# Twelve chunk buffers, one-hots made tile by tile, and a re-ordered ssp output in a graph network layer

## The chip, the cores and the metric

The kernel runs on one core of one Trainium2 chip. The time is the device time of one execution in microseconds (us), and lower is better. The kernel before takes 2761.88 us, the median of three runs that lie between 2760.01 and 2765.35 us.

## The reference

The reference is one layer of a graph network with 12500 nodes of 128 features and 212500 directed edges (`src`, `dst`), sorted by `dst`. Each edge has 20 radial values and one weight.

```python
def ssp(x):
    return jax.nn.softplus(x) - jnp.log(2.0).astype(x.dtype)
h = x @ W_in
Wij = ssp(f_ij[:, 0, :] @ W_f1 + b_f1) @ W_f2 + b_f2
x_ij = h[idx_j] * Wij * f_ij_cutoff                 # idx_j = dst (sorted)
agg = jax.ops.segment_sum(x_ij, idx_i, num_segments=n_atoms)   # idx_i = src (unsorted)
out = ssp(agg @ W_o1 + b_o1) @ W_o2 + b_o2
...
x = _layernorm(x + out, axis=-1)
```

So a row of `h` is gathered by the sorted index, multiplied with a filter that is computed per edge, and the products are summed by the unsorted index.

## The kernel before

**Tiles and groups.** A tile is 128 edges, a group is 4 tiles (512 edges), and there are 416 groups. The engines are TensorE (PE in the profile), VectorE (DVE), ScalarE (ACT), GpSimd (POOL) and SyncE (SP, which issues most loads). Each runs its own program, written out by hand in steps of one group, and they meet only at semaphores; what stands in a step, and in which order, is the order in which the functions are called in `edge_step` of that engine. `over_edges` makes loops of 6 steps out of these, with steps written out between them.

**What happens to a group.** PE computes the filter's first product (`filter_in`, L618); ACT and DVE make ssp of it (L771, L779, L787, L996); PE makes the second product (`filter_out`, L651 and L653); a one-hot from DVE (`pick_step`, L987) lets PE pick the rows of `h` (L641), which ACT scales by the weight (L797). DVE multiplies both into a ring of 3 group buffers (`msg_step`, L1008). Since the sums go by the unsorted index, the rows are first sorted coarsely: DVE computes for every edge a slot in DRAM, by counting per block of 128 nodes (`rank_step`, L1019 and L1022, once per tile; `slot_step`, L1031), and POOL scatters the four tiles of the group to those slots, row by row (`scatter`, L485).

**Chunks.** A chunk is 512 slots whose edges all belong to one block of 128 nodes. There are 716 of them, in three regions that become readable after groups 168, 300 and 416. SP loads a chunk (`load_chunk`, L395 to L409, 264 KB, with the node number in column 128 of each row), DVE makes its one-hots, 4 tiles of 128 x 128 (`hot_step`, L1033 to L1045), PE multiplies (`add_chunk`, 4 products of 128 x 128, L666), and DVE adds the result into the sums `agg_t`, which lie feature by node in SBUF (`sum_step`, L1071). There are 6 chunk buffers: the load of chunk k waits until the products of chunk k - 6 are done (L405). There are 4 one-hot buffers: L1040 waits for the products of chunk k - 4 (L1039).

**Four stages.** (1) Groups 0 to 167 without chunks. (2) Groups 168 to 415 with 2 chunks per step. (3) Steps with 2 chunks and no group. (4) Steps with 2 chunks, and in every second step one of the 25 batches of 512 nodes is finished: PE L682, ACT L816 to L822, DVE L1146 (ssp), PE L692 and L694 (product with `W_o2`), DVE L1157 (residual) and L1161 to L1184 (mean, variance and Newton steps), ACT L845, and POOL stores the batch (L528). Within a step DVE goes in this order (L1188 to L1204): first one-hot of the next step, two sums, second one-hot, residual and normalisation, output ssp.

**Buffers.** Nearly all of these lie in one `arena`, so that the tile is named `arena` in the profile. `gath` serves only a second path, for index ranges that are too wide, which these inputs don't take.

## Time and profile before

| | |
|---|---|
| median of three runs | 2761.88 us |
| the profiled execution | 2757.57 us |
| its span in the trace | 2755.7 us |
| PE, PE weight loads busy | 2113.9 us (77%), 1716.7 us (62%) |
| DVE busy | 2342.4 us (85%) |
| ACT busy | 1445.9 us (52%) |
| POOL busy | 1705.3 us (62%) |
| granted TensorE clock, mean | 0.944 |
| DMA moved | 435.20 MB, mean 158 GB/s |

Busy time is the union of an engine's instructions over the span, so instructions that overlap by their ends count once; the mean duration of a group times its count is therefore more than its busy time. The profiled execution took 1.9 us more than its span, for what lies before the first and behind the last instruction.

### The profile page before, as it was taken

What the parts mean: (1) busy time and instruction counts of PE and PEld (TensorE: products, weight loads), DVE (VectorE), ACT (ScalarE), POOL (GpSimd) and SP (SyncE); (2) the same over time, 40 slices, a digit from 0 to 9 for tenths busy, and PEclk for the clock granted to TensorE, in tenths of its full rate; (3) what the DMA queues carried; (4) which work ended last, traced back from release to release, by engine and by line L of the source; (5) the groups of instructions that cost most, each with busy time, mean ns of one, the idle gap of its engine ahead of it and who ended that gap; (6) DMA issues with size and microseconds to landing.
All of it is one profiled execution on the core that took longest, in us unless ns stands there. A gap on an engine that the chain in (4) does not pass through costs nothing.

```text
span 2755.7 us, 73574 instructions
## 1 busy us (share of the span) xinstructions
PE 2113.9 (77%) x16068; PEld 1716.7 (62%) x16068; DVE 2342.4 (85%) x8639; ACT 1445.9 (52%) x3604; POOL 1705.3 (62%) x1720
## 2 busy tenths in 40 slices
PE   4666677666666768888888888888888888777886
PEld 4544455444444557777777777777777777666775
DVE  6687777777777779999999999999999999766886
ACT  1556666666666655555555555555555555000454
POOL 4177777777777767777777777777777777200000
PEclk9788888988888889999999999999999999999998
DMA  4623333332333356666666666666766666677664
GB/s 150 215 86 99 98 96 94 98 98 92 97 98 97 94 149 187 187 190 187 188 188 189 187 188 193 194 187 186 190 188 187 187 189 177 173 191 196 194 199 133
DMA packets 237858, 435.20 MB, mean 158 GB/s; under 512 B 48844, under 2 KB 76436, under 8 KB 237668
## 3 DMA queue, kind: packets, MB, share of 16 engines
q1 hardware_dynamic: 179776, 309.51, 43.0%
q0 software_dynamic: 56256, 120.64, 12.1%
q10 hardware_dynamic: 1739, 4.09, 0.4%
q8 instruction: 31, 0.51, 0.1%
q14 instruction: 56, 0.45, 0.1%
HBM read 303.95 MB, written 130.09 MB: 158 GB/s over the span
## 4 chain that ended last, share of the span: by engine, by line
DVE 34%; issue 28%; POOL 16%; PE 8%; DMA 7%; DVEq 5%; ACT 1%; SPq 0%; POOLq 0%; ACTq 0%
POOL slots L485 16%; DVE rank_all L1019 8%; DVE arena L996 6%; DVE next_slot L1022 5%; DVE agg_t L1071 4%; PE ps L666 3%; DMA arena<-slots 3%; DVE arena L1040 3%; DMA slots<-arena,row_idx 3%; DVE arena L1008 2%; DVE row_idx L1031 1%; PE ps L694 1%; DVE pick_bits L987 1%; DVEq L1040 1%; DVEq L1056 1%
## 5 line engine op out<-in xcount | busy, mean ns | idle before, releaser
L485 POOL DMA_INDIRECT slots<-arena,row_idx x1664 | 1661.9, 999 | 640.6 <-issue 511.2
L666 PE MATMUL ps<-arena 128*128 128x128 f32 x5728 | 779.6, 282 | 274.1 <-DVE agg_t L1071 274.1
L666 PEld LDWEIGHTS ps<-arena 128*128 128x128 f32 x5728 | 689.0, 192 | 343.7 <-DVE arena L1040 264.8
L797 ACT ACTIVATE arena<-ps,cut_sb 128x128 f32<-128x128 f32 x1664 | 475.6, 368 | 407.7 <-PE ps L641 403.3
L1019 DVE SCALAR_TENSOR_TENSOR rank_all<-ramp_sb,hi_f,next_slot 128x104 f32<-128x104 f32 x1664 | 536.8, 323 | 64.0 <-DVE row_idx L1031 30.3
L1040 DVE SCALAR_TENSOR_TENSOR arena<-arena,block_low,ramp_sb 128x512 f32<-128x512 f32 x716 | 535.6, 748 | 57.4 <-DMA arena<-slots 50.0
L1022 DVE SCALAR_TENSOR_TENSOR next_slot<-ramp_sb,hi_f,next_slot 128x104 f32<-128x104 f32 x1664 | 540.1, 325 | 0.2
L653 PEld LDWEIGHTS ps<-w_f_sb,arena 128*128 128x128 f32 x3328 | 475.3, 206 | 53.7 <-issue 14.7
L653 PE MATMUL ps<-w_f_sb,arena 128*128 128x128 f32 x3328 | 475.6, 290 | 0.0
L618 PE MATMUL ps<-rbf_in,w_f_sb 128*128 128x512 f32 x832 | 467.0, 645 | 6.9 <-DMA rbf_in<-rbf_t 6.9
L651 PE MATMUL ps<-bias,ones 128*128 128x512 bf16 x416 | 168.4, 405 | 288.7 <-DVE arena L996 288.7
L651 PEld LDWEIGHTS ps<-bias,ones 128*128 128x128 bf16 x416 | 40.8, 98 | 546.2 <-DVE arena L996 474.0
L641 PE MATMUL ps<-h_win,pick_bits 128*128 128x128 bf16 x4992 | 380.1, 231 | 0.0
L641 PEld LDWEIGHTS ps<-h_win,pick_bits 128*128 128x128 bf16 x4992 | 346.0, 105 | 8.8 <-DMA h_win<-h_parts 1.4
L771 ACT ACTIVATE arena<-ps 128x512 f32<-128x512 f32 x416 | 251.4, 604 | 164.7 <-PE ps L618 164.7
L996 DVE SCALAR_TENSOR_TENSOR arena<-ps,arena 128x512 f32<-128x512 f32 x416 | 286.7, 689 | 43.9 <-ACT arena L787 42.9
L787 ACT ACTIVATE arena<-arena,half_sb 128x512 f32<-128x512 f32 x416 | 300.2, 722 | 13.5
L1008 DVE TENSOR_TENSOR arena<-ps,arena 128x512 f32<-128x512 f32 x416 | 284.8, 685 | 10.6 <-PE ps L653 10.1
L779 ACT ACTIVATE arena<-arena 128x512 f32<-128x512 f32 x416 | 262.3, 630 | 13.3
L808 ACT COPY arena<-src_f 128x4 f32 (+1 forms) x416 | 78.4, 188 | 328.7 <-DMA slots<-arena,row_idx 328.4
L528 POOL DMA_DIRECT2D out<-rbf_in x25 | 13.6, 545 | 372.6 <-ACT rbf_in L845 372.6
L1071 DVE TENSOR_TENSOR agg_t<-agg_t,ps 128x128 f32 x716 | 202.7, 283 | 45.0 <-DVE agg_t L1071 22.9
(109 smaller groups left out, 1121.0 us busy)
## 6 DMA issues: line engine op xcount, KB each, us to landing
arena<-slots SPq DMA_DIRECT2D x716, 264.0 KB
dst_rep_bits<-dst SPq DMA_DIRECT2D x208, 256.0 KB
slots<-arena,row_idx POOLq DMA_INDIRECT x1664
h_win<-h_parts SPq DMA_DIRECT2D x208, 96.0 KB
rbf_in<-rbf_t SPq DMA_DIRECT2D x208, 84.0 KB
h_parts<-agg_t SPq DMA_DIRECT2D x25, 384.0 KB, 3.4
x_in<-x_cols SPq DMA_DIRECT2D x25, 256.0 KB, 4.0
x_in<-x_rows SPq DMA_DIRECT2D x25, 256.0 KB, 3.7
```

The costliest lines, as they stand in the source:

```text
L485: nc.gpsimd.indirect_dma_start(out=slots, out_offset=bass.IndirectOffsetOnAxis(ap=row_idx[:, c % RING, q:q + 1].bitcast(u32), axis=0), in_ ...
L618: nc.tensor.matmul(ps_z[:, c % 2, :], w_f1_sb[:, :], rbf_in[:, section_slot(c), half * GROUP:(half + 1) * GROUP], start=True, stop=True).t ...
L641: last = nc.tensor.matmul(ps_h[:, c % 2, q * FEAT:(q + 1) * FEAT], lhs, rhs, start=(t == 0), stop=(t == PARTS - 1))
L653: last = nc.tensor.matmul(ps_w[:, c % 2, q * FEAT:(q + 1) * FEAT], act1[:, c % 2, q * P:(q + 1) * P], w_f2_sb[:, :], start=False, stop=(q ...
L666: last = nc.tensor.matmul(ps_c[:, turn(c, r, 2), 0:P], chunk[:, turn(c, r, CHUNK_BUFS), t, 0:FEAT], one_hot[:, turn(c, r, ONE_HOTS), t, :] ...
L797: last = nc.scalar.activation(h_cut[:, c % 2, q, :], ps_h[:, c % 2, q * FEAT:(q + 1) * FEAT], ACT.Copy, scale=cut_sb[:, ds(group(i, c) * T ...
L996: nc.vector.scalar_tensor_tensor(out=act1[:, c % 2, :], in0=ps_z[:, c % 2, :], scalar=0.0, in1=yz[:, c % 2, :], op0=ALU.max, op1=ALU.add). ...
L1008: nc.vector.tensor_tensor(ring[:, c % RING, :, 0:FEAT], ps_w[:, c % 2, :].rearrange("p (q f) -> p q f", q=4), h_cut[:, c % 2, :, :], ALU.m ...
L1019: nc.vector.scalar_tensor_tensor(out=rank_all[:, :], in0=ramp_sb[:, 0:BLOCKS], scalar=hi_f[:, ds(tile, 1)], in1=next_slot[:, region(i, c), ...
L1022: nc.vector.scalar_tensor_tensor(out=next_slot[:, region(i, c), :], in0=ramp_sb[:, 0:BLOCKS], scalar=hi_f[:, ds(tile, 1)], in1=next_slot[: ...
L1040: nc.vector.scalar_tensor_tensor(out=one_hot[:, turn(c, r, ONE_HOTS), :, :], in0=chunk[:, slot, :, FEAT].unsqueeze(2).to_broadcast([P, TIL ...
L1071: nc.vector.tensor_tensor(agg_t[:, ds(col, P)], agg_t[:, ds(col, P)], ps_c[:, turn(c, r, 2), 0:P], ALU.add).then_inc(sum_done, 1)
```

## The change

Four things change.

1. `CHUNK_BUFS` goes from 6 to 12: the load of chunk k waits for the products of chunk k - 12. Room for them comes from a larger arena (15088 in place of 13488 columns), from another layout, and from `gath`, which now lies in `x_in`. `res` now lies over `h_cut` and `ring`. SP waits once, ahead of the first load of the output stage, until all picks are done.
2. `hot_step` makes its one-hot with four instructions of 128 x 128, each a `tensor_scalar` with two scalars per partition (the block's start and the slot's node number, `ramp + start == node`), in place of one `scalar_tensor_tensor` of 128 x 512 with one such scalar and two tensors (`node - start == ramp`).
3. The output's ssp writes its 512 columns with a step of 128 values, so that neighbours in the input land 128 values apart.
4. In exchange the product with `W_o2` reads its 128 columns of `act1` side by side; before, it read every fourth value.

```diff
-CHUNK_BUFS, ONE_HOTS = 6, 4
+CHUNK_BUFS, ONE_HOTS = 12, 4
...
-        ARENA = 13488
+        ARENA = 15088
...
-        h_cut = arena[:, 8 * GROUP:10 * GROUP].rearrange("p (s q f) -> p s q f", s=2, q=TILES_PER_GROUP)
-        tail_of = 10 * GROUP
-        gath = arena[:, tail_of:tail_of + 1536].bitcast(bf16).rearrange(
+        one_hot = arena[:, 8 * GROUP:8 * GROUP + 2048].rearrange("p (s t f) -> p s t f", s=ONE_HOTS, t=TILES_PER_GROUP)
+        chunk = arena[:, 8 * GROUP + 2048:8 * GROUP + 8384].rearrange(
+            "p (s t f) -> p s t f", s=CHUNK_BUFS, t=TILES_PER_GROUP)
+        late = 8 * GROUP + 8384
+        h_cut = arena[:, late:late + 2 * GROUP].rearrange("p (s q f) -> p s q f", s=2, q=TILES_PER_GROUP)
+        ring = arena[:, late + 2 * GROUP:late + 2608].rearrange("p (s q f) -> p s q f", s=RING, q=TILES_PER_GROUP)
+
+        x_in = sb("x_in", [P, NODE_SLOTS, BATCH], f32)
+        gath = x_in[:, 0:3, :].rearrange("p s e -> p (s e)").bitcast(bf16).rearrange(
             "p (s q f) -> p s q f", s=2, q=TILES_PER_GROUP)
...
-        res = arena[:, 8 * GROUP:12 * GROUP].rearrange("p (s k f) -> p s k f", s=NODE_SLOTS, k=4)
+        res = arena[:, late:late + 4 * GROUP].rearrange("p (s k f) -> p s k f", s=NODE_SLOTS, k=4)
...
+                    if out_batch(i, c, 4) == 0:
+                        sp.wait_ge(hg_done, GROUPS)
                     res_load(0, out_batch(i, c, 4))
...
-                                            act1[:, slot, :].rearrange("f (p k) -> f k p", k=4)[:, k, :], w_o2_sb[:, :],
+                                            act1[:, slot, k * P:(k + 1) * P], w_o2_sb[:, :],
...
-                nc.vector.scalar_tensor_tensor(
-                    out=one_hot[:, turn(c, r, ONE_HOTS), :, :],
-                    in0=chunk[:, slot, :, FEAT].unsqueeze(2).to_broadcast([P, TILES_PER_GROUP, P]),
-                    scalar=block_low[:, ds(k, 1)],
-                    in1=ramp_sb[:, 0:P].unsqueeze(1).to_broadcast([P, TILES_PER_GROUP, P]),
-                    op0=ALU.subtract, op1=ALU.is_equal).then_inc(hot_done, 1)
+                for t in range(TILES_PER_GROUP):
+                    last = nc.vector.tensor_scalar(one_hot[:, turn(c, r, ONE_HOTS), t, :], ramp_sb[:, 0:P],
+                                                   block_low[:, ds(k, 1)], chunk[:, slot, t, FEAT:FEAT + 1],
+                                                   ALU.add, ALU.is_equal)
+                last.then_inc(hot_done, 1)
...
-                nc.vector.scalar_tensor_tensor(out=act1[:, slot, :], in0=ps_w[:, slot, :], scalar=0.0,
-                                               in1=yz[:, slot, :], op0=ALU.max, op1=ALU.add).then_inc(ssp2_done, 1)
+                nc.vector.scalar_tensor_tensor(out=act1[:, slot, :].rearrange("f (k p) -> f p k", k=4),
+                                               in0=ps_w[:, slot, :].rearrange("f (p k) -> f p k", k=4), scalar=0.0,
+                                               in1=yz[:, slot, :].rearrange("f (p k) -> f p k", k=4),
+                                               op0=ALU.max, op1=ALU.add).then_inc(ssp2_done, 1)
```

The queue of DVE in the loop of stage 2, from one pick to the ssp that follows the second one-hot. ISA and REGISTER_ALU are waits and address arithmetic. Before:

```order
L987 TENSOR_SCALAR pick_bits<-dst_rep_bits,base_lane 128x512
L1008 TENSOR_TENSOR arena<-ps,arena 128x4x128
L1016 REGISTER_ALU
L1019 ISA
L1019 SCALAR_TENSOR_TENSOR rank_all,slot_f<-ramp_sb,hi_f,next_slot 128x104
L1022 SCALAR_TENSOR_TENSOR next_slot<-ramp_sb,hi_f,next_slot 128x104
L1040 ISA
L1040 SCALAR_TENSOR_TENSOR arena<-arena,block_low,ramp_sb 128x512
L993 REGISTER_ALU
L996 SCALAR_TENSOR_TENSOR arena<-ps,arena 128x512
```

And of the changed kernel, at the same place; its line numbers are its own (L1042 is the one-hot, L997 the ssp):

```order
L988 TENSOR_SCALAR pick_bits<-dst_rep_bits,base_lane 128x512
L1009 TENSOR_TENSOR arena<-ps,arena 128x4x128
L1017 REGISTER_ALU
L1020 ISA
L1020 SCALAR_TENSOR_TENSOR rank_all,slot_f<-ramp_sb,hi_f,next_slot 128x104
L1023 SCALAR_TENSOR_TENSOR next_slot<-ramp_sb,hi_f,next_slot 128x104
L1042 ISA
L1042 TENSOR_SCALAR arena<-ramp_sb,block_low,arena 128x128 x4
L994 REGISTER_ALU
L997 SCALAR_TENSOR_TENSOR arena<-ps,arena 128x512
```

Nothing has changed its place: where one instruction of 512 columns stood, four of 128 stand, with one wait ahead of the first.

The queue of DVE in stage 4, the stretch between two normalisations, before:

```order
L1184 SCALAR_TENSOR_TENSOR rstd<-mean_var,rstd 128x4
L1040 SCALAR_TENSOR_TENSOR arena<-arena,block_low,ramp_sb 128x512
L1056 TENSOR_LOAD sum_col
L1071 ISA
L1071 TENSOR_TENSOR agg_t<-agg_t,ps 128x128
L1071 ISA
L1071 TENSOR_TENSOR agg_t<-agg_t,ps 128x128
L1040 SCALAR_TENSOR_TENSOR arena<-arena,block_low,ramp_sb 128x512
L1146 SCALAR_TENSOR_TENSOR arena<-ps,arena 128x512
L1040 SCALAR_TENSOR_TENSOR arena<-arena,block_low,ramp_sb 128x512
```

And now:

```order
L1186 SCALAR_TENSOR_TENSOR rstd<-mean_var,rstd 128x4
L1042 TENSOR_SCALAR arena<-ramp_sb,block_low,arena 128x128 x4
L1056 TENSOR_LOAD sum_col
L1071 ISA
L1071 TENSOR_TENSOR agg_t<-agg_t,ps 128x128
L1071 ISA
L1071 TENSOR_TENSOR agg_t<-agg_t,ps 128x128
L1042 TENSOR_SCALAR arena<-ramp_sb,block_low,arena 128x128 x4
L1146 SCALAR_TENSOR_TENSOR arena<-ps,arena 128x128x4
L1042 TENSOR_SCALAR arena<-ramp_sb,block_low,arena 128x128 x4
```

Here too only the one-hots have another form, and the ssp of L1146 walks its operands in 128 groups of 4.

## Rows read from the trace of the kernel before

**Rows 1.** Stages 2, 3, 4: length, busy PE, PEld, DVE, ACT, POOL; PEclk, DMA share, GB/s.

```profile
1009.00:2355.00 1346.00, 1156.16 (x9564) 965.94 (x9563) 1301.88 (x4895) 781.23 (x1959) 988.19 (x981) 1.00 0.68 188
2370.00:2545.00 175.00, 125.37 (x988) 115.23 (x987) 120.32 (x248) 0.00 (x0) 0.00 (x0) 1.00 0.72 191
2565.00:2725.00 160.00, 134.67 (x865) 117.72 (x865) 137.84 (x457) 75.45 (x174) 10.36 (x19) 1.00 0.69 198
```

**Rows 2.** The same stretches, DVE L1040 (the one-hots) alone.

```profile
1009.00:2355.00 1346.00, 366.30 (x490) 1.00 0.68 188
2370.00:2545.00 175.00, 92.25 (x124) 1.00 0.72 191
2545.00:2725.00 180.00, 66.96 (x91) 1.00 0.69 198
```

**Rows 3.** DVE in order of time in stage 2: start, duration, instruction.

```profile
1500.45 0.33 DVE L1022 SCALAR_TENSOR_TENSOR next_slot<-ramp_sb,hi_f,next_slot 128x104 f32<-128x104 f32 x1
1500.69 0.75 DVE L1040 SCALAR_TENSOR_TENSOR arena<-arena,block_low,ramp_sb 128x512 f32<-128x512 f32 x1
1501.36 0.69 DVE L996 SCALAR_TENSOR_TENSOR arena<-ps,arena 128x512 f32<-128x512 f32 x1
1501.96 0.32 DVE L1019 SCALAR_TENSOR_TENSOR rank_all<-ramp_sb,hi_f,next_slot 128x104 f32<-128x104 f32 x1
...
1506.04 0.75 DVE L1040 SCALAR_TENSOR_TENSOR arena<-arena,block_low,ramp_sb 128x512 f32<-128x512 f32 x1
```

**Rows 4.** Groups by form: busy us, mean ns of one, idle before.

```profile
L1040 DVE SCALAR_TENSOR_TENSOR arena<-arena,block_low,ramp_sb 128x512 f32<-128x512 f32 x716 | 535.6, 748 | 57.4 <-DMA arena<-slots 50.0 <-PE ps L666 6.1 <-issue 0.4
L996 DVE SCALAR_TENSOR_TENSOR arena<-ps,arena 128x512 f32<-128x512 f32 x416 | 286.7, 689 | 43.9 <-ACT arena L787 42.9
L869 DVE TENSOR_SCALAR arena<-arena 128x1920 int32<-128x1920 int32 x1 | 1.2, 1160 | 4.8 <-DMA arena<-src_turned 4.8
L1089 DVE TENSOR_SCALAR agg_t<-ramp_sb,block_f 104x216 f32<-104x216 f32 x1 | 0.3, 327 | 0.0
L787 ACT ACTIVATE arena<-arena,half_sb 128x512 f32<-128x512 f32 x416 | 300.2, 722 | 13.5
L779 ACT ACTIVATE arena<-arena 128x512 f32<-128x512 f32 x416 | 262.3, 630 | 13.3
L835 ACT ACTIVATE rstd<-rstd 128x4 f32<-128x4 f32 x25 | 5.1, 206 | 0.8
L845 ACT ACTIVATE rbf_in<-arena,rstd 128x128 f32<-128x128 f32 x100 | 40.8, 479 | 0.6 <-DVE rstd L1184 0.6
```

**Rows 5.** All instructions of L987: ns min/median/max; then POOL in stage 2, in order of time.

```profile
L987 DVE TENSOR_SCALAR pick_bits<-dst_rep_bits,base_lane x416: 340/349/574, 117.6 to 2344.8; 128x512 bf16<-128x512 int16 x139
...
1502.58 0.96 POOL L485 DMA_INDIRECT slots<-arena,row_idx  x1 [0.30 <-issue]
1503.84 0.96 POOL L485 DMA_INDIRECT slots<-arena,row_idx  x1 [0.30 <-issue]
```

**Rows 6.** SP's queue in stage 3 (2390 to 2500): issues and DMA, then its waits.

```profile
arena<-slots SPq DMA_DIRECT2D x77, 264.0 KB
...
SPq L406 <- PE ps L666: 10.9, 25, 0.9
```

**Rows 7.** DVE in stage 3, in order of time; idle before it in brackets.

```profile
2443.01 0.75 DVE L1040 SCALAR_TENSOR_TENSOR arena<-arena,block_low,ramp_sb 128x512 f32<-128x512 f32 x1
2443.95 0.75 DVE L1040 SCALAR_TENSOR_TENSOR arena<-arena,block_low,ramp_sb 128x512 f32<-128x512 f32 x1 [0.18 <-PE ps L666]
2445.32 0.75 DVE L1040 SCALAR_TENSOR_TENSOR arena<-arena,block_low,ramp_sb 128x512 f32<-128x512 f32 x1
```

**Rows 8.** The wait for L694 in stage 4, and the weight loads and products of L694 and L653.

```profile
DVE arena L1157 <- PE ps L694: 9.2, 20, 1.6
...
L694 PEld LDWEIGHTS ps<-w_o_sb,arena 128*128 128x128 f32 x200 | 48.6, 326 | 0.6 <-issue 0.3
L653 PEld LDWEIGHTS ps<-w_f_sb,arena 128*128 128x128 f32 x3328 | 475.3, 206 | 53.7 <-issue 14.7
```

More of the change, by code:

```diff
@@ L177, in gnn_program @@
                             for k in range(4))
-        h_cut = arena[:, 8 * GROUP:10 * GROUP].rearrange("p (s q f) -> p s q f", s=2, q=TILES_PER_GROUP)
-        tail_of = 10 * GROUP
-        gath = arena[:, tail_of:tail_of + 1536].bitcast(bf16).rearrange(
-            "p (s q f) -> p s q f", s=2, q=TILES_PER_GROUP)
-        chunk = arena[:, tail_of + 1536:tail_of + 4704].rearrange(
-            "p (s t f) -> p s t f", s=CHUNK_BUFS, t=TILES_PER_GROUP)
-        one_hot = arena[:, tail_of + 4704:tail_of + 6752].rearrange(
-            "p (s t f) -> p s t f", s=ONE_HOTS, t=TILES_PER_GROUP)
-        ring = arena[:, tail_of + 6784:tail_of + 8368].rearrange(
-            "p (s q f) -> p s q f", s=RING, q=TILES_PER_GROUP)
-        x_in = sb("x_in", [P, NODE_SLOTS, BATCH], f32)
+        one_hot = arena[:, 8 * GROUP:8 * GROUP + 2048].rearrange("p (s t f) -> p s t f", s=ONE_HOTS, t=TILES_PER_GROUP)
[6 more added lines that the diff above has]
+        gath = x_in[:, 0:3, :].rearrange("p s e -> p (s e)").bitcast(bf16).rearrange(
+            "p (s q f) -> p s q f", s=2, q=TILES_PER_GROUP)
         h_out = agg_t[:, 6144:9216].bitcast(bf16).rearrange("p (s k t f) -> p s k t f", s=NODE_SLOTS, k=4, t=PARTS)
```

## The prediction

> **What bounds the kernel now.** I read the busy time by stage first, because the mean of 85% for DVE hides stages with different limits. In stage 2 DVE is busy for 1301.88 of 1346 us, or 97%, with PE at 86% and POOL at 73% [rows 1]. The order of time shows the same: each instruction of DVE starts before the one ahead of it has ended, and a step takes 1506.04 - 1500.69 = 5.35 us [rows 3]. So each nanosecond more or less of DVE in stage 2 is on the path, down to the point where POOL takes over: its transfers follow each other every 1503.84 - 1502.58 = 1.26 us, four in a step, 5.04 us [rows 5]. In stage 3 DVE is busy for 120.32 of 175 us and PE for 125.37 [rows 1]; neither is the bound. There the loads are: 50.0 us of the idle time ahead of the one-hots ended with a chunk that landed [rows 4]. SP issued 77 chunks in 110 us and waited for a free buffer for only 10.9 us of it [rows 6], so its own work of reading an address and issuing is (110 - 10.9) / 77 = 1.29 us per chunk, of the 175 / 124 = 1.41 us that a chunk takes [rows 2]. In stage 4 DVE is at 86% and PE at 84% [rows 1], in a chain over both; there DVE waits 9.2 us in all for the last product [rows 8]. Stage 1 has no chunks and no part of the change.
>
> **What a one-hot costs now and then.** Now it is 748 ns long, and the next instruction starts 1501.36 - 1500.69 = 0.67 us after it [rows 3, 4]. This distance from start to start is what counts, since the ends overlap by 0.08 us.
>
> Then it is four `tensor_scalar` of 128 columns. No row has one with two scalars per partition, so I build it from three parts.
>
> - *Columns.* L1022 and L1040 are of one form, with 104 and 512 columns: (0.67 - 0.24) / 408 = 1.05 ns per column [rows 3]. `tensor_scalar` is about twice as fast: L869 without a scalar per partition took 1160 ns for 1920 columns, L1089 with one 327 ns for 216; with the 59 ns that such a scalar costs (next part), (1160 + 59 - 327) / 1704 = 0.52 ns per column [rows 4]. For 128 columns that is 0.067 us.
> - *The start, with one scalar per partition.* L1022 holds the next start for 0.24 us, less 104 columns, 0.131. L1040: 0.67 less 512 columns, 0.135 [rows 3]. L1089: 327 ns less 216 x 0.52 and less the overlap, 0.135 [rows 4]. I take 0.133.
> - *The second scalar.* On DVE the first costs 748 - 689 = 59 ns in duration (L1040 against L996, which has none) and 0.67 - 0.60 = 0.07 us from start to start [rows 3, 4]. Whether a second costs the same again shows only on ACT. One scalar adds 722 - 630 = 92 ns there. Columns cost (630 - 206) / 508 = 0.83 ns, so the form of 128 without a scalar would be 206 + 124 x 0.83 = 309 ns; L845 with two takes 479, so two add 170 ns, twice as much [rows 4]. By that nearest row I take 0.065 us for the second, with bounds 0 and 0.09.
>
> Sum: 0.067 + 0.133 + 0.065 = 0.265 us per tile, 1.06 us per chunk, against 0.67: **0.39 us more per chunk**. Bounds: 0.80 us (+0.13) if the second scalar is free; 4 x (0.133 + 0.133 + 0.065) = 1.32 us (+0.65) if the form with two scalars runs at 1.04 ns per column.
>
> **Stage 2.** 490 one-hots [rows 2] x 0.39 = **+191 us**. At 97% busy nothing hides it. A step becomes 6.13 us, so POOL (5.04) and PE (86% of 5.35 is 4.6) only get more slack. The twelve buffers bring nothing here: inside stage 2 DVE runs without a gap [rows 1, 3], so no load is late. Beyond that, SP issues the chunks in one queue with the groups' own loads, which wait for PE, so that it can't run far ahead however many chunk buffers are free.
>
> **Stage 3.** 62 steps of 2.82 us. Where no load is late, DVE needs in a step, from second one-hot to second one-hot, 2445.32 - 2443.01 - 0.18 = 2.13 us [rows 7]. Plus 0.78 that is 2.91 us. SP needs 2 x 1.29 = 2.58. With twelve buffers its wait for a buffer goes and loads run ahead, but DVE is the late one now: 62 x (2.91 - 2.82) = **+6 us**. What the buffers bring is eaten by the one-hots.
>
> **Stage 4.** 91 one-hots [rows 2] x 0.39 = +35 us, DVE being nearly continuous. The product with `W_o2` gets faster: its weight loads take 326 ns when they read every fourth value, and 206 ns in L653 where they read side by side [rows 8]. That is up to 8 x 0.12 = 1 us per batch, but DVE waits only 9.2 us in all for it [rows 8], so -9 us. Sum **+26 us**. The strided write of the ssp (25 instructions) has no row. Its bounds are 0 and, if each value paid what a value pays in L694's load, (326 - 206) / 128 = 0.94 ns, 512 x 0.94 = 0.48 us each, +12 us in all. I take 0, since DVE's 1.04 ns per value already exceed that price, and keep 12 for the range. On reads the loads of L694 agree with a rule of the Trainium skill (SBUF — State Buffer, "Door 1: The DMA port swizzle"): SBUF has lines of 16 bytes, and a pattern that goes to a new line with each value pays. By that rule the write pays too, which is the upper bound.
>
> **Sum.** 191 + 6 + 26 = +223 us. Profiled: 2757.6 + 223 = 2981 us; the median of the runs before is 4.3 us above the profiled execution, so **2985 us**. SP's added wait costs nothing, the picks having ended before stage 3; the new layout changes no instruction's form.
>
> **The rivals.**
>
> 1. *The second scalar is free.* +0.13 per chunk: 490 x 0.13 = +64. In stage 3 DVE needs 2.39 us, SP's 2.58 is the bound, and the buffers free it of its waits: 62 x (2.58 - 2.82) = -15. Stage 4: 91 x 0.13 - 9 = +3. Total +52, 2814 us. For it: one instruction might fetch both at once. Against: ACT doesn't.
> 2. *One column per 1.04 ns.* +0.65: 490 x 0.65 = 319, stage 3 62 x (2.13 + 1.30 - 2.82) = 38, stage 4 91 x 0.65 - 9 = 50, total +407, 3169 us. Against it: L1089 would need 225 ns for its columns and have 102 left for a start that takes 215 elsewhere (748 less 533).
> 3. *Faster: the starts hide behind each other.* Four equal instructions in a row, with no wait between, might fetch scalars while the one ahead streams. A tile would then hold DVE for 0.067 plus the start without scalars, 0.067 (L996: 0.60 less 512 columns), 0.134 us, a chunk 0.54, or -0.13. Stage 2: -64 (POOL's pace allows no more than 0.31 x 245 = 76). Stage 3 -15, stage 4 -12 - 9. Total -100, 2662 us. It decides as soon as a tile holds DVE for less than 0.67 / 4 = 0.167 us. Against: L1022, whose scalar is the one that L1019 has just read, still holds 0.24 us [rows 3]. The Trainium skill has a rule by which it would go this way (VectorE: DVE Perf Modes, "The TRN2 errata"): 58 cycles plus the columns over the mode's rate for an instruction from SBUF to SBUF. By it a tile is 122 cycles, an estimate of 0.127 us. The trace disagrees for instructions with a scalar, whose start alone is 0.133 us here.
> 4. *POOL and DVE block each other.* L987, a fast `tensor_scalar` in use, has a median of 349 ns and a maximum of 574 [rows 5]: now and then it is held for 0.225 us. There will be eight more such instructions per step. If a quarter of them were held that long, 0.056 x 8 x 245 = +110 us on top, 3095 us. Against: the median of 349 lies 9 ns above the minimum, so few are held. The Trainium skill names a cause (SBUF — State Buffer, "Who interferes with whom"): a DVE instruction in a fast mode and GpSimd take one shared port in turn.
>
> **How the numbers follow.** The forecast has 60% (2955 to 3025), rival 1 20%, rival 4 8%, rival 2 6%, rival 3 4%, and 2% goes to gains of the buffers that make up for the rest. A measurement of this kernel can tell about 0.2% (5.5 us) from no change. Faster 5%, same 2%, slower 93%. The range goes from rival 1 with some room, 2800, to the forecast with the strided write and a third of rival 4, 3045; it leaves out some 17%.
>
> **What would show it.** In the groups by form, 2864 one-hot tiles near 345 ns long (67 of columns, 215 and 65 of start); rival 1 says near 280, rival 2 near 410. In the order of time they start 0.265 us apart. Stage 2 should take about 1537 us with DVE at 97%. In stage 3 DVE should no longer wait for loads. L694's weight loads should be near 206 ns and the wait of L1157 gone. The prediction is wrong if tiles start less than 0.21 us apart, or if stage 2 has gaps on DVE that end with POOL or PE.

## The result, and the profile of the changed kernel

The changed kernel takes 3036.43 us (median of 4 runs, 3034.92 to 3037.16), the kernel before 2760.95 us in the same comparison (4 runs, 2753.83 to 2765.35). The ratio is 1.1000, with a 95% interval of 1.0976 to 1.1024: 275 us slower. The forecast was 2985 us. Direction and range were right, but one term of the sum was missing, and it is worth more than the 51 us between forecast and result: a tile that was priced a little too high made up for part of it.

Its profiled execution took 3034.92 us, with a span of 3033.1 us; before they were 2757.57 and 2755.7. The spans differ by 277.4 us.

**Where the time went.** I compared the start of three instructions that both programs have. The last addition of a chunk (L1071) before DVE waits for the third region's first chunk starts at 2610.0 us instead of 2359.9, so 250 us are lost by there. The first statistics of stage 4 start at 2813.2 instead of 2559.6: stage 3 adds 3.5. The last ones start at 3019.4 instead of 2742.0: stage 4 adds 24. Forecast were 191, 6 and 26.

The windows of the changed kernel, laid out as in [rows 1] (length, busy PE, PEld, DVE, ACT, POOL; granted clock, DMA share, GB/s), for stages 2, 3 and 4:

```profile
1009.00:2605.00 1596.00, 1207.47 (x9452) 990.60 (x9574) 1490.24 (x6380) 778.54 (x1961) 963.22 (x983) 0.96 0.55 159
2625.00:2768.00 143.00, 101.50 (x801) 93.21 (x802) 130.29 (x502) 0.00 (x0) 0.00 (x0) 1.00 0.73 197
2813.00:3010.00 197.00, 140.49 (x925) 119.46 (x937) 178.79 (x738) 81.48 (x188) 11.30 (x20) 0.95 0.55 158
```

In stage 2 DVE is busy for 1490.24 of 1596 us, or 93%, where it was 97%. A slower instruction on an engine that is the bound should raise its share, not lower it. So something beside the one-hots has come in. In stage 3 DVE is now at 91% where it was at 69% [rows 1]. The granted clock was 1.00 in all three stages before; it is 0.96 in stage 2 and 0.95 in stage 4 now.

**The one-hots** are as forecast. DVE in order of time in stage 2, to be read beside [rows 3], and then all tiles (ns minimum/median/maximum):

```profile
1604.24 0.32 DVE L1023 SCALAR_TENSOR_TENSOR next_slot<-ramp_sb,hi_f,next_slot 128x104 f32<-128x104 f32 x1
1604.48 1.10 DVE L1042 TENSOR_SCALAR arena<-ramp_sb,block_low,arena 128x128 f32<-128x128 f32 x4
1605.51 0.68 DVE L997 SCALAR_TENSOR_TENSOR arena<-ps,arena 128x512 f32<-128x512 f32 x1
...
L1042 DVE TENSOR_SCALAR arena<-ramp_sb,block_low,arena x2864: 315/340/551, 998.4 to 3001.8; 128x128 f32<-128x128 f32 x191
```

Four tiles hold DVE for 1605.51 - 1604.48 = 1.03 us, 0.257 us each (forecast 0.265). A chunk costs 1.03 - 0.67 = 0.36 us more. The tiles are 350 ns long in the mean, 340 in the median (forecast near 345).

**The gaps.** The part of stage 2 in which the unrolled loop of DVE runs over the groups 168 to 299 I call its first part (1025 to 1893 us), the loop over the groups 300 to 415 its second (1893 to 2604 us). Both loops do six steps in a pass, with the same work. DVE's groups of the rank (busy us, mean ns | idle before, by what ended it), first in the kernel before (the same first part, 1024 to 1723 us):

```profile
L1019 DVE SCALAR_TENSOR_TENSOR rank_all<-ramp_sb,hi_f,next_slot 128x104 f32<-128x104 f32 x509 | 164.3, 323 | 15.0 <-DVE row_idx L1031 9.8
```

and in the changed kernel, first part and second part:

```profile
L1020 DVE SCALAR_TENSOR_TENSOR rank_all<-ramp_sb,hi_f,next_slot 128x104 f32<-128x104 f32 x511 | 162.2, 317 | 84.3 <-issue 71.6 <-DVE row_idx L1032 8.1
...
L1020 DVE SCALAR_TENSOR_TENSOR rank_all<-ramp_sb,hi_f,next_slot 128x104 f32<-128x104 f32 x458 | 145.3, 317 | 13.7 <-DVE row_idx L1032 8.6
```

In the first part 71.6 us of idle time on DVE ended with "issue", which is time in which the engine waited for nothing that the profile shows. It is 19 gaps of 3.8 us, one in each pass of the loop, always at the same place. Two of them in order of time, one pass apart; then the DMA queue that brings instructions to the engines (packets, MB), in that one pass, in the whole kernel before, and in the whole changed kernel, a fence for each:

```profile
1116.26 0.33 DVE L1020 SCALAR_TENSOR_TENSOR rank_all<-ramp_sb,hi_f,next_slot 128x104 f32<-128x104 f32 x1 [3.85 <-issue]
1157.74 0.33 DVE L1020 SCALAR_TENSOR_TENSOR rank_all<-ramp_sb,hi_f,next_slot 128x104 f32<-128x104 f32 x1 [3.85 <-issue]
```
```profile
q14 instruction: 5, 0.04, 0.3%
```
```profile
q14 instruction: 56, 0.45, 0.1%
```
```profile
q14 instruction: 154, 1.26, 0.1%
```

In a pass with a gap 5 packets of 8192 bytes of code come in. The kernel before fetched 56 such packets in all, the changed one 154. The changed code is longer: DVE's loop has 298 instructions in a pass where it had 263. So the reading to be tested is that DVE stands still in each pass because its code is fetched again.

The trace also shows where in the pass it stands still: right behind the branch that leads back to the loop's start. DVE's own queue (DVEq) at the first of the two gaps, the branch and the loop's first instruction:

```profile
L320 DVEq COMPARE_BRANCH  x1: 72/72/72, 1112.3 to 1112.3; - x1
L320 DVEq FUSED_REGOPS  x1: 74/74/74, 1115.9 to 1115.9; - x1
```

In the kernel before, the same instruction comes 0.2 us behind the branch (1127.0 and 1127.2). The gaps also pull down TensorE's granted clock. PE is nearly idle in them (busy for 1.05 of the 4 us from 1112 to 1116), and behind this one the clock is at its lower level, 1.2 GHz: 0.50 from 1117 to 1123 us, 1.00 again from 1124 on.

**The rest.** The ssp with the strided write (to be read beside L694's loads and the wait of L1157 in [rows 8]; the lines are now L695 and L1159), in the changed kernel and, first, in the kernel before:

```profile
L1146 DVE SCALAR_TENSOR_TENSOR arena<-ps,arena 128x512 f32<-128x512 f32 x25 | 17.1, 686 | 3.1 <-ACT arena L822 3.1
```
```profile
L1146 DVE SCALAR_TENSOR_TENSOR arena<-ps,arena 128x512 f32<-128x512 f32 x25 | 26.2, 1047 | 2.4 <-ACT arena L823 2.3
L1159 DVE TENSOR_TENSOR arena<-ps,x_in 128x512 f32<-128x512 f32 x25 | 17.0, 682 | 0.9 <-PE ps L695 0.9
L695 PEld LDWEIGHTS ps<-w_o_sb,arena 128*128 128x128 f32 x200 | 27.9, 201 | 1.6 <-issue 0.3
```

The write costs 1047 - 686 = 361 ns, 25 times, 9 us. The weight loads fell from 326 to 201 ns and the wait from 9.2 to 0.9 us. No idle time of DVE ends with POOL. POOL waits for DVE instead, where its transfers followed each other without such a wait in [rows 5]:

```profile
1604.94 0.96 POOL L486 DMA_INDIRECT slots<-arena,row_idx  x1 [1.27 <-DVE arena L1009]
```

In stage 3 (2650 to 2780 us) no instruction of DVE waits for a chunk any more. The waits of that stretch, the engine that waits, for what, us in total, times, longest:

```profile
PE ps L667 <- DVE agg_t L1071: 38.2, 46, 1.0
PEld ps L667 <- DVE arena L1042: 36.2, 38, 1.0
```

PE waits for DVE's one-hots and additions: DVE is the late one there, as the forecast had it.

### The profile page after: what moved, and what is told of

Its sections match the earlier page's. It is cut to its first block, busy times and chain, and to the rows that moved or that the text cites. A ratio compares the mean times of both kernels' runs of the same rounds, so it can differ in the third digit from the quotient of the medians.

```text
span 3033.1 us, 75748 instructions
## 1 busy us (share of the span) xinstructions
PE 2137.7 (70%) x15872; PEld 1728.0 (57%) x16068; DVE 2604.8 (86%) x10787; ACT 1441.5 (48%) x3604; POOL 1680.5 (55%) x1720
## 4 chain that ended last, share of the span: by engine, by line
DVE 47%; issue 23%; POOL 12%; DVEq 5%; PE 5%; DMA 5%; ACT 1%; POOLq 0%; ACTq 0%; SPq 0%
DVE arena L1042 19%; POOL slots L486 12%; DVE rank_all L1020 7%; DVE arena L997 5%; DVE next_slot L1023 5%; DMA slots<-arena,row_idx 4%; PE ps L667 3%; DVE agg_t L1071 3%; DVE arena L1009 3%; DVE row_idx L1032 1%; DVEq L1056 1%; DVEq L1042 1%; DVE pick_bits L988 1%; DVEq L1017 1%; DVEq L1071 1%
## 5 line engine op out<-in xcount | busy, mean ns | idle before, releaser
L486 POOL DMA_INDIRECT slots<-arena,row_idx x1664 | 1637.1, 984 | 914.8 <-DVE arena L1009 461.7
L667 PE MATMUL ps<-arena 128*128 128x128 f32 x5728 | 819.0, 292 | 477.8 <-DVE agg_t L1071 477.4
L667 PEld LDWEIGHTS ps<-arena 128*128 128x128 f32 x5728 | 725.3, 201 | 547.6 <-DVE arena L1042 401.2
L1042 DVE TENSOR_SCALAR arena<-ramp_sb,block_low,arena 128x128 f32<-128x128 f32 x2864 | 815.6, 350 | 18.2 <-DMA arena<-slots 17.3
L1020 DVE SCALAR_TENSOR_TENSOR rank_all<-ramp_sb,hi_f,next_slot 128x104 f32<-128x104 f32 x1664 | 530.5, 319 | 133.5 <-issue 71.6
L642 PE MATMUL ps<-h_win,pick_bits 128*128 128x128 bf16 x4992 | 397.2, 237 | 0.0
L642 PEld LDWEIGHTS ps<-h_win,pick_bits 128*128 128x128 bf16 x4992 | 362.4, 108 | 9.9 <-DMA h_win<-h_parts 1.3
L997 DVE SCALAR_TENSOR_TENSOR arena<-ps,arena 128x512 f32<-128x512 f32 x416 | 283.9, 682 | 43.7 <-ACT arena L788 42.8
L652 PE MATMUL ps<-bias,ones 128*128 128x512 bf16 x236 | 95.8, 406 | 196.4 <-DVE arena L997 195.7
L1071 DVE TENSOR_TENSOR agg_t<-agg_t,ps 128x128 f32 x716 | 200.7, 280 | 34.7 <-DVE agg_t L1071 22.2
```

Source lines behind the costliest of these rows:

```text
L486: nc.gpsimd.indirect_dma_start(out=slots, out_offset=bass.IndirectOffsetOnAxis(ap=row_idx[:, c % RING, q:q + 1].bitcast(u32), axis=0), in_ ...
L642: last = nc.tensor.matmul(ps_h[:, c % 2, q * FEAT:(q + 1) * FEAT], lhs, rhs, start=(t == 0), stop=(t == PARTS - 1))
L667: last = nc.tensor.matmul(ps_c[:, turn(c, r, 2), 0:P], chunk[:, turn(c, r, CHUNK_BUFS), t, 0:FEAT], one_hot[:, turn(c, r, ONE_HOTS), t, :] ...
L997: nc.vector.scalar_tensor_tensor(out=act1[:, c % 2, :], in0=ps_z[:, c % 2, :], scalar=0.0, in1=yz[:, c % 2, :], op0=ALU.max, op1=ALU.add). ...
L1020: nc.vector.scalar_tensor_tensor(out=rank_all[:, :], in0=ramp_sb[:, 0:BLOCKS], scalar=hi_f[:, ds(tile, 1)], in1=next_slot[:, region(i, c), ...
L1042: last = nc.vector.tensor_scalar(one_hot[:, turn(c, r, ONE_HOTS), t, :], ramp_sb[:, 0:P], block_low[:, ds(k, 1)], chunk[:, slot, t, FEAT:F ...
```

## The experiments

Two theories stood against each other for what the forecast lacked. *A*: the gaps come from the place and length of DVE's code. *B*: they come from what the tiles do, the `tensor_scalar` instructions or the changed order of waits around them. Runs 1, 2, 4 and 5 shared one measurement of the kernel before, 2761.01 us; for runs 3 and 8 it was 2759.51, for runs 6, 7 and 9 2761.51.

### 1. The kernel before with a longer loop

```diff
                     op0=ALU.subtract, op1=ALU.is_equal).then_inc(hot_done, 1)
+                for _ in range(6):
+                    dve.wait_ge(prep_done, PREP_STEPS)
```

> The kernel before, with three wait instructions that are already fulfilled behind each one-hot, so that DVE's code is as long as with the tiles and each loop stands where it stands there (the loop of stage 2's first part has 275 instructions in place of 239 and starts at the 917th instruction). The one-hot is the old one. Theory A (the gaps of 3.7 us once per loop in the changed kernel are code that is fetched again because the loop straddles one block too many): the gaps appear here too, about 20 of 3.7 us between 1060 and 1710 us, some 75 us more, near 2836 us, with some 160 instruction fetches in place of 68. Theory B (the gaps come from the tiles themselves, by the shared port or the scalars): no gaps, 2761 us and up to 10 for the waits. Theory C (only length counts, not place): gaps in both loops of stage 2, 38 of them, near 2900 us.

Measured: 2872.53 us (2867.63 to 2878.85), ratio 1.0411, interval 1.0393 to 1.0429. The old one-hot is still there, and the added waits are for something long done. The six waits become three instructions, the loop 299 long. First part of stage 2 (1023 to 1808 us), and one of the gaps:

```profile
L1019 DVE SCALAR_TENSOR_TENSOR rank_all<-ramp_sb,hi_f,next_slot 128x104 f32<-128x104 f32 x509 | 162.6, 319 | 85.4 <-issue 74.2 <-DVE row_idx L1031 6.7
...
1064.78 0.33 DVE L1019 SCALAR_TENSOR_TENSOR rank_all<-ramp_sb,hi_f,next_slot 128x104 f32<-128x104 f32 x1 [3.89 <-issue]
```

19 gaps of 3.8 us at the same place, and again 154 packets of code. So the gaps need no `tensor_scalar`; A stands. Of the 111 us, 86 lie in the first part (785 us for 699), 73 of them in the gaps. The rest is 13 in the first part, 5 in the second, 7 in stage 3 and 12 in stage 4 (194.9 us for 182.4), some 37 in all. I take it for the price of the waits themselves; no run has the waits without the gaps.

### 2. The changed kernel with its code shifted by 44 instructions

```diff
             nc.vector.memset(ones_f[:, :], 1.0).then_inc(prep_done, 1)
+            for _ in range(88):
+                dve.wait_ge(prep_done, 1)
```

> The changed kernel with 44 wait instructions that are already fulfilled at the start of DVE's program, so that every later loop stands 44 instructions further on; nothing else differs. Theory A (place of the loop): the gaps of 3.7 us are gone, 75 us less, near 2960 us, instruction fetches back to some 70. Theory B (tiles) and theory C (length of the loop): still 3036 us with the same gaps.

Measured: 3060.50 us (3056.02 to 3065.88), ratio 1.1078, interval 1.1060 to 1.1097: slower than the changed kernel, where 2960 was expected. The rank's groups, first part (1031 to 1823) and second part (1823 to 2635):

```profile
L1022 DVE SCALAR_TENSOR_TENSOR rank_all<-ramp_sb,hi_f,next_slot 128x104 f32<-128x104 f32 x511 | 162.1, 317 | 15.3 <-DVE row_idx L1034 9.8
...
L1022 DVE SCALAR_TENSOR_TENSOR rank_all<-ramp_sb,hi_f,next_slot 128x104 f32<-128x104 f32 x458 | 145.6, 318 | 109.2 <-issue 103.6 <-DVE row_idx L1034 0.5
```

The gaps have left the first part and come up in the second: 17 of 6.1 us each. DVE's own queue shows two standstills in each: about 3.5 us behind the branch, then the loop's first instruction (L320), then 2.3 us more before the second one (L1021). One pass:

```profile
L320 DVEq COMPARE_BRANCH  x1: 72/72/72, 1936.7 to 1936.7; - x1
L320 DVEq FUSED_REGOPS  x1: 74/74/74, 1940.4 to 1940.4; - x1
...
L1021 DVEq ALU_OP  x1: 40/40/40, 1942.8 to 1942.8; - x1
```

What I had missed is that the shift moves both loops. The number was wrong and the theory the stronger for it: the work of both parts is untouched, and only the place of the code decides which loop pays.

### 3. The changed kernel shifted by 80 instructions

I chose the shift such that neither loop stands where one had shown gaps.

```diff
+            for _ in range(160):
+                dve.wait_ge(prep_done, 1)
```

> The changed kernel with 80 fulfilled wait instructions at the start of DVE's program in place of the 44 of the shifted kernel, whose gaps had moved from the first loop of stage 2 to the second. Counted with the accumulator reads, a loop of 298 instructions showed gaps where it began at place 41 or 67 of a stretch of 256, and none at 23, 24 or 85. Here the two loops begin at places 121 and 103. Theory (code is fetched again where the loop covers three stretches of 256): no gaps in either loop, some 75 fetches less, step 6.19 us in both, near 2958 us. Rival (a shift only moves the gaps about, one of the loops always has them): 3035 to 3060 us.

Measured: 2962.65 us (2958.05 to 2967.46), ratio 1.0734, interval 1.0714 to 1.0754 (before: 2759.51). Its rows: stage 2 in one window, then the rank in the first part (1032 to 1825) and the second (1825 to 2536), then the code fetched:

```profile
1009.00:2536.00 1527.00, 1181.45 (x9479) 959.29 (x9603) 1494.29 (x6407) 780.19 (x1964) 968.73 (x987) 0.99 0.57 167
...
L1022 DVE SCALAR_TENSOR_TENSOR rank_all<-ramp_sb,hi_f,next_slot 128x104 f32<-128x104 f32 x511 | 162.1, 317 | 15.3 <-DVE row_idx L1034 9.6
...
L1022 DVE SCALAR_TENSOR_TENSOR rank_all<-ramp_sb,hi_f,next_slot 128x104 f32<-128x104 f32 x458 | 145.4, 317 | 13.7 <-DVE row_idx L1034 8.6
...
q14 instruction: 60, 0.49, 0.1%
```

No gap in either part, 60 packets of code in place of 154, and 80 instructions more than the changed kernel, yet it is 74 us faster. DVE is busy for 98% of stage 2, and the granted clock is back at 0.99. In this execution stage 2 begins some 7 us later than in that of the changed kernel (the first addition of a chunk at 1017.8 us for 1010.6; run 7, without added waits, has it at 1015.8), so the stage itself takes near 1520 of the window's 1527 us. This is the changed kernel without the missing term.

**Where the loops stood.** Counted in the program of each kernel from the first instruction of DVE, modulo 256 (the block size of the rule below), the loops began at these places. A count of the instructions in the traces puts every first loop 4 places and every second one 5 places lower, so the distances between the kernels are the same:

```
kernel                      loop 1 (length)   loop 2   gaps
before                      5   (263)         136      none
changed                     41  (298)         23       loop 1
tiles alone (4)             41  (299)         24       loop 1
longer loop (1)             41  (299)         24       loop 1
shifted by 44 (2)           85  (298)         67       loop 2
shifted by 80 (3)           121 (298)         103      none
```

### 4. The tiles alone

The kernel before with the four `tensor_scalar` of the change, and nothing else of it.

```diff
-                nc.vector.scalar_tensor_tensor(
-                    out=one_hot[:, turn(c, r, ONE_HOTS), :, :],
...
+                for t in range(TILES_PER_GROUP):
+                    last = nc.vector.tensor_scalar(one_hot[:, turn(c, r, ONE_HOTS), t, :], ramp_sb[:, 0:P],
+                                                   block_low[:, ds(k, 1)], chunk[:, slot, t, FEAT:FEAT + 1],
+                                                   ALU.add, ALU.is_equal)
+                last.then_inc(hot_done, 1)
```

> The kernel before with the one-hots made tile by tile and nothing else: six buffers, the old ssp. Theory (DVE is the bound once tiles are in, so buffers bring nothing then): like the changed kernel within 8 us, near 3036 us, gaps included, as the loop starts at the 917th instruction too. Rival (the buffers hide load waits in stage 3 even with tiles): 15 us slower, near 3050 us.

Measured: 3038.41 us (3034.91 to 3042.24), ratio 1.1008, interval 1.0990 to 1.1027. That is the changed kernel to within the measurement, with the same 19 gaps. The tiles make the whole loss. By stages the two profiled executions differ a little: without the buffers stage 3 takes 6 us longer (217.4 for 211.1, from the last rank of stage 2 to the first statistics), and stages 2 and 4 are 3 and 2 us shorter. In stage 4 the tiles alone cost 204.2 - 182.4 = 22 us.

### 5. The change without the tiles

The changed kernel with the old one-hot put back (the diff of run 4, the other way round).

> The changed kernel with the old one-hot, one instruction of 512 columns; twelve buffers and the re-ordered ssp stay. Theory (one-hots cost it all): stage 2 as before at 5.35 us per step, stage 3 faster since SP no longer waits for buffers (62 x (2.58 - 2.82) = -15 us), stage 4 -9 us for L694 and +7 us for the strided ssp (25 x 0.29); near 2744 us. Rival (buffers bring nothing, the strided write costs as much as it gives): 2761 us. Rival (the new layout costs in stage 2): over 2765 us.

Measured: 2751.70 us (2748.15 to 2755.27), ratio 0.9964, interval 0.9950 to 0.9978. The rest of the change is worth 9 us. With 5.5 us as the least that can be told, it is a small but real gain, and it comes out only when DVE is not slowed.

### 6. Twelve buffers alone

The kernel before with the twelve buffers and their layout, one-hot and ssp as they were.

```diff
-CHUNK_BUFS, ONE_HOTS = 6, 4
+CHUNK_BUFS, ONE_HOTS = 12, 4
```

> The kernel before with twelve chunk buffers and the new layout alone. Theory (with the old one-hot, stage 3 is paced by SP's own 1.29 us per chunk once it needn't wait for buffers): stage 3 some 13 us shorter, near 2748 us. Rival (stage 3 is paced by how many loads are in flight): 25 us shorter or more, near 2735 us. Rival (buffers bring nothing alone): 2761 us.

Measured: 2749.99 us (2746.52 to 2754.17, 6 runs), ratio 0.9958, interval 0.9946 to 0.9970 (before in this comparison: 2761.51). Expected were 2748. In its stage 3 (2400 to 2530 us) SP waits for no buffer; of the waits for chunks this is left:

```profile
DVE arena L1041 <- DMA arena<-slots: 15.8, 30, 0.8
```

In the same stretch of the kernel before it was:

```profile
DVE arena L1040 <- DMA arena<-slots: 23.9, 38, 0.9
```

A hundred chunks take 131.4 us for 141.7. That is 1.31 us a chunk, the pace at which SP reads an address and issues, which the prediction had worked out as 1.29. So the buffers free SP of its waits and nothing more.

### 7. The strided write alone

The kernel before with the ssp's output in product order, and the product reading side by side.

```diff
-                                            act1[:, slot, :].rearrange("f (p k) -> f k p", k=4)[:, k, :], w_o2_sb[:, :],
+                                            act1[:, slot, k * P:(k + 1) * P], w_o2_sb[:, :],
...
-                nc.vector.scalar_tensor_tensor(out=act1[:, slot, :], in0=ps_w[:, slot, :], scalar=0.0,
-                                               in1=yz[:, slot, :], op0=ALU.max, op1=ALU.add).then_inc(ssp2_done, 1)
+                nc.vector.scalar_tensor_tensor(out=act1[:, slot, :].rearrange("f (k p) -> f p k", k=4),
+                                               in0=ps_w[:, slot, :].rearrange("f (p k) -> f p k", k=4), scalar=0.0,
+                                               in1=yz[:, slot, :].rearrange("f (p k) -> f p k", k=4),
+                                               op0=ALU.max, op1=ALU.add).then_inc(ssp2_done, 1)
```

> The kernel before with the re-ordered ssp alone (strided write on DVE, product with W_o2 reading side by side). Theory (stage 4 gains what the wait of L1157 was, 9 us, and loses 25 x (1047 - 686) ns = 9 us on DVE): no change that can be told, 2761 us within 4. Rival (the strided write is beside the path): 2752 us. Rival (it is on the path and the product isn't): 2770 us.

Measured: 2762.68 us (2756.08 to 2765.89, 11 runs) against 2761.51 (17 runs), ratio 1.0002, interval 0.9993 to 1.0011: no change. Its rows:

```profile
L1146 DVE SCALAR_TENSOR_TENSOR arena<-ps,arena 128x512 f32<-128x512 f32 x25 | 26.4, 1057 | 2.7 <-ACT arena L822 2.6
L694 PEld LDWEIGHTS ps<-w_o_sb,arena 128*128 128x128 f32 x200 | 30.4, 218 | 1.8 <-issue 0.3
L1159 DVE TENSOR_TENSOR arena<-ps,x_in 128x512 f32<-128x512 f32 x25 | 17.1, 686 | 4.8 <-PE ps L694 4.8
```

The write is 25 x (1057 - 686) = 9.3 us dearer and the wait for the product falls from 9.2 to 4.8 us. By the total the one offsets the other to within the measurement: the ordering has been moved from one engine to another, not saved. Two things stay unseparated. The new ssp also walks its operands in 128 groups of 4, so that the 371 ns more may not be the write's stride alone. And with the shorter product PE is busy for less of stage 4 (141.49 of the 183 us from 2567 to 2750, where it was 153.33 from 2559 to 2742) and the granted clock is 0.95 there in place of 0.99; how much of the product's gain went into that, no run shows.

### 8. One scalar per partition in place of two, and none

Both start from run 3, which has no gaps. Here the block's constant is left out, so that the one-hots compare with the wrong value and the sums mean nothing; the tiles are as many and as large, and the loops of stage 2 are 291 instructions long in place of 298, still without a gap. In the second of them the chunk's scalar goes as well. Both are one execution with a profile each.

```diff
-                                                   block_low[:, ds(k, 1)], chunk[:, slot, t, FEAT:FEAT + 1],
+                                                   0.0, chunk[:, slot, t, FEAT:FEAT + 1],
```

> As the kernel with 80 waits, but the tile of the one-hot has one scalar per partition: the block's start is replaced by the constant 0, so the sums are not the reference's. Theory (each scalar costs about 0.065 us on DVE): tiles start 0.257 - 0.065 = 0.19 us apart, and last 340 - 60 = 280 ns. Rival (the second scalar is free, and the tile costs 0.257 for another reason): still 0.257 us and 340 ns.

Measured: 2811.92 us. All tiles, then four of them and the instruction behind them:

```profile
L1044 DVE TENSOR_SCALAR arena<-ramp_sb,arena x2864: 251/279/485, 1001.6 to 2780.2; 128x128 f32<-128x128 f32 x191
...
1501.28 0.87 DVE L1044 TENSOR_SCALAR arena<-ramp_sb,arena 128x128 f32<-128x128 f32 x4
1502.06 0.69 DVE L999 SCALAR_TENSOR_TENSOR arena<-ps,arena 128x512 f32<-128x512 f32 x1
```

```diff
-                                                   0.0, chunk[:, slot, t, FEAT:FEAT + 1],
+                                                   0.0, 5.0,
```

> As the kernel with 80 waits, but both scalars of the tile are constants, so that the one-hots and the sums are not the reference's. Theory: tiles start 0.13 us apart (0.067 for columns, 0.067 for the start) and last 215 ns; a chunk costs 0.53 us, less than the 0.67 of the old form, and stage 2 is bound by POOL at 5.05 us per step plus what a loop adds. Rival: 0.19 us, if the form of the instruction and not its scalars makes the start.

Measured: 2718.08 us. The same views:

```profile
L1044 DVE TENSOR_SCALAR arena<-ramp_sb x2864: 196/218/456, 1005.2 to 2686.2; 128x128 f32<-128x128 f32 x191
...
1503.56 0.62 DVE L1044 TENSOR_SCALAR arena<-ramp_sb 128x128 f32<-128x128 f32 x4
1504.10 0.68 DVE L999 SCALAR_TENSOR_TENSOR arena<-ps,arena 128x512 f32<-128x512 f32 x1
```

With two, one and no scalar per partition the median tile is 340, 279 and 218 ns long, and DVE is held for 0.257, (1502.06 - 1501.28) / 4 = 0.195 and (1504.10 - 1503.56) / 4 = 0.135 us. Each scalar costs 61 ns, the second as much as the first. The price follows the number of scalars and is paid by each instruction, so cutting one instruction into four pays it four times. In the last of these kernels the step is 5.22 us in the median, where I had expected 5.05, POOL's own pace; DVE's tiles are there at times held up (0.150 us from start to start in the mean, 0.135 in the median). I did not follow that up.

### 9. Product order taken from the sums, and addresses read at once

Both try for a version that beats the two kernels; both keep the twelve buffers and the old one-hot. The first lets PE read the sums in product order ahead of the ssp, so that no one writes with a stride.

```diff
-                nc.tensor.matmul(ps_w[:, slot, :], w_o1_sb[:, :], agg_t[:, b * BATCH:(b + 1) * BATCH],
+                nc.tensor.matmul(ps_w[:, slot, :], w_o1_sb[:, :],
+                                 agg_t[:, b * BATCH:(b + 1) * BATCH].rearrange("f (p k) -> f k p", k=4),
                                  start=False, stop=True).then_inc(z2_done, 1)
```

> The kernel with the twelve buffers alone, in which the order for the last product is made by PE: L682 reads the sums with a step of 4 values, and the ssp writes side by side as before. Theory (the strided write on DVE ate what the faster product gave): 9 us less than with the buffers alone, near 2739 us. Rival (PE pays for the strided read of 512 columns as much as it gains in L694): no gain over the buffers alone.

Measured: 2750.95 us (2744.12 to 2754.50), ratio 0.9963, interval 0.9950 to 0.9976, the same as the buffers alone (2749.99), as the rival had it. In the profiled executions stage 4 takes 178.3 us for 181.9, so a gain of 3 or 4 us may hide in the spread of 10 us between executions. The matmul that reads the sums (L682 before, L683 here), before and here:

```profile
L682 PE MATMUL ps<-agg_t,w_o_sb 128*128 128x512 f32 x50 | 25.5, 592 | 0.0
```
```profile
L683 PE MATMUL ps<-agg_t,w_o_sb 128*128 128x512 f32 x50 | 49.0, 1069 | 0.0
```

It pays 1069 - 592 = 477 ns for reading every fourth value. The stride has only been moved a third time, and what that leaves is too small to tell.

The second lets SP read the addresses of a whole loop pass at once, since SP's pace bounds stage 3. It also drops the range check of each address; the two are not separated.

```diff
-                first = sp.value_load(first_i[0:1, ds(k, 1)], min_val=0, max_val=(GROUPS + REGIONS - 1) * GROUP)
+                first = firsts[c, r]
```
```diff
+            def read_firsts(i, c):
...
+                n = steps * CHUNKS_PER_GROUP
+                _, read = nc.values_load_multi_w_load_instructions(
+                    first_i[0:1, ds(chunk_of(i, c, 0), n)], engines=[mybir.EngineType.SP], min_val=0,
...
+                for k in range(n):
+                    firsts[c + k // CHUNKS_PER_GROUP, k % CHUNKS_PER_GROUP] = read[k]
```

> As the kernel with the order made by PE, and SP reads the addresses of all chunks of a loop pass at once and without an assert per address. Theory (stage 3 is paced by SP's reading of addresses, of which some 0.5 us per chunk falls away in the loop): stage 3 is paced by PE and DVE at 2.2 to 2.35 us per step in place of 2.6, some 15 us less, near 2724 us. Rival (the DMA is the limit of stage 3 at 190 GB/s): no gain.

Measured: 2743.55 us (2736.89 to 2745.52), ratio 0.9933, interval 0.9921 to 0.9946: 18 us faster than the kernel before, and the fastest of those that compute the layer. That is 7 us less than the kernel just above, where 15 were expected. A hundred chunks of stage 3 take 124.9 us, 131.4 in run 6. DVE waits for no chunk there any more, and SP waits for buffers again, 51.7 us of 130, so the bound has gone over to DVE and PE behind it.

## Why the prediction was right and where it was wrong

**Right: what bounds stage 2, and the price of a tile.** It built 0.265 us from columns, a start and a second scalar, and 0.257 was measured. The term it was least sure of, 0.065 for the second scalar with bounds 0 and 0.09, is 0.062 by section 8 (0.257 - 0.195). It came from ACT, where two scalars took nearly twice what one did; on DVE they do too, but that the two engines would agree was a guess. The forecast of 0.39 us more per chunk was 0.03 too high, 490 x 0.03 = 15 us in stage 2.

**Wrong: "Stage 2 should take about 1537 us with DVE at 97%."** It took 1596 at 93%. The step that failed is the sum of stage 2, "490 one-hots x 0.39 = +191 us": it counted what DVE executes and had no term for the code that it must be given. Six more tiles in a step lengthened the loop from 263 to 298, and at the place where the first loop stands DVE stands still in each pass while code comes in. Measured are 19 gaps of 3.8 us, 72 us, and 74 us is what run 3 gains when the loops are moved. With 15 us too much and some 74 missing, 191 should become 250, and 250 was measured. In run 3, without the missing term, stage 2 takes near 1520 us with DVE at 98%: there the forecast of 1537 is 17 us too high, which is the tile's price again. The result lies in the range by luck: its upper end of 3045 left room for the strided write and for a third of rival 4, not for this.

The instruction queue stands in the profile of the kernel before with its 56 packets, and I passed over it. A change that adds six instructions to each step of an unrolled loop should have had the code as a rival, with a price.

**Wrong: the strided write at 0.** The instructions took 9 us more, three quarters of the upper bound of 12, though run 7 shows that the shorter wait and other work make up for it. I had reasoned that DVE's 1.04 ns per value would cover the stride; the rows say 361 / 512 = 0.71 ns per value on top of it, where the upper bound had 0.94. The Trainium skill (SBUF — State Buffer, "Door 1: The DMA port swizzle") has each access that goes to a new line of 16 bytes pay. The 361 ns agree with that in direction, and I should have given the term more than 0.

**Near in number, not in each step: stages 3 and 4.** Stage 3 lost 3.5 us where 6 were forecast, with DVE the late one and the loads no longer waited for. The buffers alone bring 12 us (run 6), and the tiles eat them. Stage 4 lost 24 where 26 were forecast, but that is two misses that cancel. The tiles alone cost 22 us there in run 4, where the forecast had 35, and the rest of the change adds 2 where it had -9. For the tiles the step that failed is "DVE being nearly continuous", at 86% busy: between the first and the last statistics there are 82 one-hots (the others of the forecast's 91 lie ahead of them), which would be 82 x 0.36 = 30 us, so 8 us lie beside other work. For the rest it is the write, which was put at 0 and eats what the shorter wait gives.

**The rivals.** The first, the free second scalar (2814 us), is refuted by section 8. Its first kernel, with one scalar, is priced as that rival prices the changed one, and took 2811.92 us. The second wanted tiles near 410 ns, the third starts below 0.167 us; neither is in the trace. The fourth, POOL and DVE blocking each other, wanted a quarter of the tiles held by 0.225 us; the median is 340, the mean 350 and the maximum 551 ns, so a tile loses 10 ns at the mean, and no gap of DVE ends with POOL. The gaps were there, but with "issue" behind them, and none of the rivals had named that.

**What stays open.** That the place of the code decides is shown: in runs 1 to 3 the gaps come, move from one loop to the other and go, while the loops' work stays as it is. The rule behind it is a fit. The Trainium skill says that most engines hold 512 instructions (PE holds more), filled in blocks of 256, and that a taken branch to a place outside the two blocks at hand forces a fetch before execution can go on (Runtime: NRT & Kernel Launch, "Instruction fetch mechanics"). The trace agrees in that DVE stands still right behind the branch back, for about 3.5 us. By that rule a loop of 298 is safe unless it touches three blocks. All places in the table above agree if the first instruction counted stands between places 174 and 188 of a block, but I chose that number to fit. The second standstill of run 2 speaks for 188: there the loop starts at place 67, and 67 + 188 = 255 is the last of a block, so the loop's second instruction would lie in the next one, and it is what DVE waits for, 2.3 us more. That would be why a pass pays 6.1 us there and 3.8 at the other place, but no run was made to test it. Stage 1 pays nothing: its loop of 186 instructions goes on 0.2 us behind each branch in the kernel before, in the changed kernel and in runs 2 and 3.

## What to carry to other kernels

- Cutting one instruction into smaller ones pays the start and each scalar per partition again for each piece. Count the price from start to start: here 0.135 us plus 0.06 per scalar for a tile of 128 columns. By the prediction's rate of 0.52 ns per column, only 0.067 us of that is columns, an estimate. A faster rate per column must first earn that back.
- When a change adds instructions to a loop, compare the packets of the instruction queue before and after, and look on the bounding engine for one gap per pass that ends with "issue". If they are there, shift the code before you blame the new instructions: here that was worth 74 us.
- A stride that must be paid once can be put on one engine or another. Here three ways of placing it came out the same to within the measurement; ask first whether the engine that takes it has time to spare where it happens.

## What the runs showed of the hardware that I had not expected

- A loop of 298 or 299 instructions on DVE ran freely at five places of its program (23, 24, 85, 103 and 121) and stood still for 3.8 or 6.1 us in each pass at two others (41 and 67). The instructions of the loop take no longer there; the cost is a standstill behind the branch back, and with it the granted clock of PE falls to its lower level for some us.
- DVE pays for a write with a stride of 512 bytes: 512 values, walked in groups of 4, took 1047 to 1057 ns, 686 side by side. PE pays for its moving operand with a stride of 16 bytes too: 1069 ns for 592.
- Waits for something long done are not free on the bounding engine: with three instructions of them behind each one-hot, run 1 is some 37 us slower beyond its gaps.
